# The last batch in three parts: the first query tile as one part of all four head groups

### What does this kernel compute?

```python
def block(x):                       # x (32, 256, 128)
    xn = layernorm(x)
    s = attn(xn)
    g = silu(ffn(xn))
    return x + s * g

def attn(x, ...):                   # 16 heads of 8, S = 256
    xn = layernorm(x) * ln1_g + ln1_b
    q, k, v = split(xn @ in_proj_w.T + in_proj_b)       # per head
    scores = q @ k.T / sqrt(8) + causal_mask(rel_pos)   # -inf above the diagonal
    o = softmax(scores) @ v
    x = x + o @ out_w.T + out_b
    xm = layernorm(x) * ln2_g + ln2_b
    return x + relu(xm @ w1.T + b1) @ w2.T + b2         # hidden 512

def ffn(x, ...):
    xp = x shifted by one position, zero first
    r = sigmoid((mu_r * x + (1 - mu_r) * xp) @ W_r.T)
    k = (mu_k * x + (1 - mu_k) * xp) @ W_k.T
    return r * (square(relu(k)) @ W_v.T)
```

### What does the change do?

The last batch is cut into three parts. Parts 0 and 1 stay; the third part holds tile 0 for all four groups, with four units, and four blocks of 128 columns in each score bank. VectorE, which repeats the subtraction for one head slot of the last part from the score bank, now does it for four blocks instead of two. The middle block of the third batch is evicted by VectorE instead of ScalarE, ahead of the heads of tile 1, and its statistics stand between the row maxima of the third part. TensorE makes the value products of the third batch and its attention output between two pairs of units, both value products of tile 1 behind part 1, turns the middle block between the third and fourth unit of the last part, and makes the value products of tile 0 ahead of the attention output of tile 1. ScalarE places its subtractions for part 1 between the exponentials of part 0.

```diff
--- before.py
+++ after.py
@@ -48,9 +48,9 @@
 UNITS = 3
 
 
-PARTS = 4
+PARTS = 3
 BIG_PARTS = 2
-PART_UNITS = (4, 4, 2, 2)
+PART_UNITS = (4, 4, 4)
 QUERY_ORDER = (1, 0)
 
 SQUARE = 32
@@ -258,8 +258,7 @@
 
             if m < BIG_PARTS:
                 return [(2 * m + w, 1, slice(w * SEQ, (w + 1) * SEQ)) for w in range(2)]
-            first = 2 * (m - BIG_PARTS)
-            return [(first + w, 0, slice(w * TILE, (w + 1) * TILE)) for w in range(2)]
+            return [(grp, 0, slice(grp * TILE, (grp + 1) * TILE)) for grp in range(GROUPS)]
 
         def part_columns(m):
             return part_tiles(m)[-1][2].stop
@@ -504,7 +503,6 @@
             part_less_max(2)
             power2(LATE)
             norm2(LATE)
-            part_less_max(3)
             residual(LAST)
             without_down(LATE)
             for k, t in enumerate(QUERY_ORDER):
@@ -709,20 +707,18 @@
             exponentiate(g, 2)
             part_less_max(0, 3)
             hidden(1, 1)
-            for m in range(1, PARTS - 1):
-                for i in range(PART_UNITS[m - 1]):
-                    part_exponentiate(m - 1, i)
-                part_less_max(m, 2)
-                part_less_max(m, 3)
-                if m == 1:
-                    tanh_y(1)
-            m = PARTS - 1
-            part_exponentiate(m - 1, 0)
-            part_less_max(m, 2)
-            part_exponentiate(m - 1, 1)
-            take_middle(LATE)
-            part_exponentiate(m, 0)
-            part_exponentiate(m, 1)
+            part_exponentiate(0, 0)
+            part_exponentiate(0, 1)
+            part_less_max(1, 2)
+            part_exponentiate(0, 2)
+            part_exponentiate(0, 3)
+            part_less_max(1, 3)
+            tanh_y(1)
+            for i in range(PART_UNITS[1]):
+                part_exponentiate(1, i)
+            part_less_max(2, 2)
+            for i in range(PART_UNITS[2]):
+                part_exponentiate(2, i)
             hidden(LATE, 0)
             hidden(LATE, 1)
             tile_middle(0, QUERY_ORDER[0])
@@ -865,6 +861,12 @@
                 ins.then_inc(s_mv2, 1)
                 dve.wait_ge(s_mv2, b + 1)
                 nc.vector.tensor_scalar(lnb[:, 0], mv2[:, :, 1], EPS, None, ALU.add).then_inc(s_var2, 1)
+
+            def take_middle(b):
+                dve.wait_ge(s_x2Tps, b + 1)
+                dve.wait_ge(s_upps, 2 * b)
+                nc.vector.tensor_scalar(xmT[:], bank[MIDDLE_BANK[b]][:, 0:SEQ], col(C_G2), col(C_L2), ALU.mult,
+                                        ALU.add).then_inc(s_xmT, 1)
 
             def part_row_max(m, j):
 
@@ -1017,6 +1019,8 @@
             for m in range(PARTS):
                 for j in range(GROUP):
                     part_row_max(m, j)
+                    if m == 2 and j == 1:
+                        middle_stats(LATE)
                 if m == 0:
                     product(1)
                 if m == 1:
@@ -1025,9 +1029,8 @@
                     turn_back(LATE)
                     gates(1)
                     gate_down(1)
-                if m == 2:
-                    middle_stats(LATE)
             part_less_max(PARTS - 1, 3)
+            take_middle(LATE)
             tile_heads(0, QUERY_ORDER[0])
             tile_stats(0, QUERY_ORDER[0])
             tile_heads(1, QUERY_ORDER[1])
@@ -1253,36 +1256,20 @@
                     if cols.stop == part_columns(m):
                         ins.then_inc(s_part, 1)
 
-                if m == PARTS - 1:
-
+                for tile in part_tiles(m):
                     for j in range(GROUP):
-                        for tile in part_tiles(m):
-                            product(j, *tile)
-                else:
-                    for tile in part_tiles(m):
-                        for j in range(GROUP):
-                            product(j, *tile)
+                        product(j, *tile)
 
             def turn_part(m, i):
                 ps = claim(f"psB{i % 2}", (s_pprob, first_unit(m) + i + 1))
-                if m < BIG_PARTS:
-                    if i < 2:
-                        pe.wait_ge(s_pless01, m + 1)
-                    else:
-                        pe.wait_ge(s_pless23, 2 * m + i - 1)
-                elif i == 0:
+                if i < 2:
                     pe.wait_ge(s_pless01, m + 1)
-                elif m < PARTS - 1:
-                    pe.wait_ge(s_pless23, 2 * m + 2)
+                elif m == PARTS - 1 and i == 3:
+                    pe.wait_ge(s_pagain3, 1)
                 else:
-                    pe.wait_ge(s_pless23, 2 * m + 1)
-                    pe.wait_ge(s_pagain3, 1)
+                    pe.wait_ge(s_pless23, 2 * m + i - 1)
                 for n in range(GROUP):
-                    if m < BIG_PARTS:
-                        block = part_score(m)[:, i, n * TILE:(n + 1) * TILE]
-                    else:
-                        block = part_score(m)[:, 2 * i + n // 2, n % 2 * TILE:(n % 2 + 1) * TILE]
-                    ins = turn(ps[:, n * TILE:(n + 1) * TILE], block)
+                    ins = turn(ps[:, n * TILE:(n + 1) * TILE], part_score(m)[:, i, n * TILE:(n + 1) * TILE])
                 ins.then_inc(s_pturned, 1)
 
             def weigh_tile(k, t, u):
@@ -1290,13 +1277,13 @@
                 ps = claim("psQ", (s_theads, k + 1)) if u == 0 else bank["psQ"]
                 pe.wait_ge(s_v, PAIRS)
                 for gg in range(2):
-                    m = u if t else BIG_PARTS + u
+                    m = u if t else BIG_PARTS
                     pe.wait_ge(s_pprob, first_unit(m + 1))
                     for kt in range(t + 1):
                         for j in range(GROUP):
                             o = ps[ROWS * j:ROWS * (j + 1), 0:SEQ].rearrange("p (n u q) -> p n u q", u=2, q=SQUARE)
-                            at = gg * SEQ + kt * TILE if t else j % 2 * SEQ + gg * TILE
-                            pr = part_prob(m, j if t else j // 2)[:, at:at + TILE].rearrange("p (n q) -> p n q", q=SQUARE)
+                            at = gg * SEQ + kt * TILE if t else (2 * u + gg) * TILE
+                            pr = part_prob(m, j)[:, at:at + TILE].rearrange("p (n q) -> p n q", q=SQUARE)
                             ins = nc.tensor.matmul(o[:, :, u], vst[:, LAST, kt, group_heads(2 * u + gg)[j], :], pr,
                                                    start=(gg == 0 and kt == 0), stop=(gg == 1 and kt == t),
                                                    skip_group_check=True)
@@ -1406,27 +1393,31 @@
             turn_scores(g, 2)
             up(1, 1)
             mix_y(1)
-            for m in range(1, PARTS):
-                part_scores(m)
-                for i in range(PART_UNITS[m - 1]):
-                    turn_part(m - 1, i)
-                if m == 1:
-                    weigh_values(2 * LATE + 1)
-                    down_half(1, 0)
-                    down_half(1, 1)
-                if m == 2:
-                    attend(LATE)
-                    weigh_tile(0, 1, 0)
-                if m == 3:
-                    weigh_tile(0, 1, 1)
-                    turn_middle(LATE)
-
-            turn_part(PARTS - 1, 0)
+            part_scores(1)
+            turn_part(0, 0)
+            turn_part(0, 1)
+            weigh_values(2 * LATE + 1)
+            turn_part(0, 2)
+            turn_part(0, 3)
+            down_half(1, 0)
+            down_half(1, 1)
+            part_scores(2)
+            turn_part(1, 0)
+            turn_part(1, 1)
+            attend(LATE)
+            turn_part(1, 2)
+            turn_part(1, 3)
+            weigh_tile(0, 1, 0)
+            weigh_tile(0, 1, 1)
+            turn_part(2, 0)
+            turn_part(2, 1)
+            turn_part(2, 2)
+            turn_middle(LATE)
+            turn_part(2, 3)
             up(LATE, 0)
-            turn_part(PARTS - 1, 1)
-            tile_attend(0, 1)
             weigh_tile(1, 0, 0)
             weigh_tile(1, 0, 1)
+            tile_attend(0, 1)
             up(LATE, 1)
             tile_attend(1, 0)
             tile_turn(0, 1)
```

### Where does the old version spend its time?

The page is one execution under the profiler, slowest core; times in us unless marked ns, Lnnn a source line. Parts: engine busy times, 40 slices in busy tenths (PEclk is TensorE's granted clock), DMA queues, the critical chain, the costliest instruction groups (busy, mean ns, idle before and its releaser), DMA issues. The chain is left out here.

```text
span 97.7 us, 2849 instructions; the slowest of 8 cores (96.5 to 97.7 us)
## 1 busy us (share of the span) xinstructions
PE 89.6 (92%) x963; PEld 67.8 (69%) x963; DVE 76.0 (78%) x385; ACT 65.5 (67%) x150; POOL 66.8 (68%) x92
## 2 busy tenths in 40 slices
PE   5978798999999999999999999999899899898880
PEld 1326577776776779677776896879669786758780
DVE  4476999998996849999999788874859769585561
ACT  6024497889886967878968784678985577455520
POOL 7739589899451959894797797709891719941740
PEclk9999999999999999999999999999999999999999
DMA  2798998100000000000000000000020100000012
GB/s 57 123 167 215 338 302 323 44 0 0 3 7 0 0 0 10 0 0 0 3 7 0 0 0 10 0 0 0 0 60 0 54 3 7 0 0 0 3 51 64
DMA packets 3359, 4.52 MB, mean 46 GB/s; under 512 B 272, under 2 KB 2448, under 8 KB 3344
## 3 DMA queue, kind: packets, MB, share of 16 engines
q1 hardware_dynamic: 3344, 4.34, 16.1%
HBM read 3.81 MB, written 0.52 MB: 44 GB/s over the span
## 5 line engine op out<-in xcount | busy, mean ns | idle before, releaser
L806 DVE CUSTOM_DVE_ANT_0 score<-psS,relA 128x128 f32<-128x128 f32 x96 | 27.6, 351 | 3.5 <-PE psS L1157 3.5
L392 POOL TENSOR_TENSOR score<-negmax,score 128x256 f32<-128x256 f32 (+1 forms) x24 | 19.3, 826 | 8.2 <-DVE negmax L806 8.2
L588 ACT ACTIVATE prob<-psB 128x512 f32<-128x512 f32 x36 | 20.2, 593 | 6.3 <-PE psB L1057 6.3
L1057 PE MATMUL psB<-cst,score 128*128 128x128 f32 x144 | 20.9, 280 | 0.2
L1057 PEld LDWEIGHTS psB<-cst,score 128*128 128x128 f32 x144 | 15.6, 141 | 6.4 <-issue 4.9
L580 ACT ACTIVATE score<-score,negmax 128x128 f32<-128x128 f32 (+1 forms) x40 | 15.5, 450 | 3.7 <-DVE negmax L806 3.6
L873 DVE CUSTOM_DVE_ANT_0 late<-psS,relA 128x256 f32<-128x256 f32 (+1 forms) x32 | 9.2, 354 | 1.9 <-PE psS L1251 1.8
L620 ACT ACTIVATE prob<-psB 128x512 f32<-128x512 f32 x12 | 6.7, 594 | 4.7 <-PE psB L1057 4.7
L1194 PE MATMUL psQ<-prob,vst 128*32 128x256 f32 (+1 forms) x192 | 9.0, 329 | 0.0
L1152 PE MATMUL psS<-kM,qT 32*128 32x128 f32 x96 | 8.3, 321 | 0.8 <-DVE score L818 0.4
L369 POOL TENSOR_TENSOR kM<-kT,cst 128x1024 f32<-128x1024 f32 (+1 forms) x4 | 7.2, 1789 | 2.4 <-ACT kT L547 2.4
(11 more groups left out here) (165 smaller groups left out, 177.2 us busy)
## 6 DMA issues: line engine op xcount, KB each, us to landing
relA<-in_rel_qk SPq DMA_DIRECT2D x3, 512.0 KB, 9.5
cst<-in_consts SPq DMA_DIRECT2D x1, 704.0 KB, 10.5
xin<-in_x SPq DMA_DIRECT2D x4, 128.0 KB, 5.8
relA<-in_rel_qk SPq DMA_DIRECT2D x2, 256.0 KB, 7.3
out<-yo SPq DMA_DIRECT2D x3, 128.0 KB, 1.9
cst<-in_consts SPq DMA_DIRECT2D x1, 256.0 KB, 9.1
cst<-in_consts SPq DMA_DIRECT2D x1, 200.5 KB, 4.5
out<-yo SPq DMA_DIRECT2D x2, 64.0 KB, 1.6
```

The costliest lines, as they stand in the source:

```text
L392: ins = nc.gpsimd.tensor_tensor(rows, top, rows, ALU.subtract)
L588: nc.scalar.activation(prob[:, g % HELD, i], bank[f"psB{i % 2}"][:], ACT.Exp).then_inc(s_prob, 1)
L806: ins = nc.vector.tensor_tensor_reduce(out=score[:, g % 2, j, keys], in0=bank[f"psS{j}"][:, keys], in1=relA[:, n % HEADS, SEQ - (t + 1) * ...
L1057: return nc.tensor.transpose(dst, src, ident)
```

### What were the times without the change?

| | |
|---|---|
| time, median of 3 runs | 99.17 us (99.14 to 99.36) |
| the profiled execution | 99.59 us |
| its span on the slowest core | 97.7 us |
| granted TensorE clock, 40 slices | 9 (90% or more) in each |
| PE busy | 89.6 us (92%) |
| PE weight loads | 67.8 us (69%) |
| VectorE (DVE) busy | 76.0 us (78%) |
| ScalarE (ACT) busy | 65.5 us (67%) |
| GpSimd (POOL) busy | 66.8 us (68%) |
| exponential of one unit of the last batch (L620, 128x512) | 0.594 us mean, x12 |
| half of the up projection of the third batch (L1224), in the chain of waits | 0.87 us |
| row maximum of the last batch (L873, with other forms) | 0.354 us mean, x32 |

### What did the forecast say?

No engine is full near the end; one chain through the last batch bounds the kernel. Tile 1's output comes 1.1 us late, less 0.15 for closer transposes: +0.95, so 100.1 us, range 99.1 to 100.9.

### Faster or slower?

Run time stayed within half a per cent, up by 0.49%.

The changed kernel takes 99.70 us (median of 13 runs, 99.41 to 102.95) against 99.31 us (99.11 to 101.54, 13 runs) of the kernel before beside it. The ratio is 1.0049, with a 95% interval of 1.0026 to 1.0072: slower by about half a microsecond. One of the 13 runs of each kernel (102.95 and 101.54 us) was in a slower state of the chip and, like its kind in the experiments, is left out of the ratios and of the counts of cores. The result is on the forecast side and inside the forecast range, but it is half of the forecast +0.95 us, and it does not come from where the forecast saw it.

The account below looks back on a forecast made before the run.

Parts of the forecast that it names:

- the forecast side: Whole kernel: slower than the kernel before, chance 0.77, against 0.14 faster and 0.09 within 0.2%.
- the delay that the forecast counted on: Near the end: attention output of tile 1 reaches VectorE near 86.65 us instead of 85.55, 1.1 us late.
- when the second value products of tile 1 end: TensorE, last batch: near 81.4 us and not 82.45, as eight transposes no longer stand ahead of them.
- the 2.8 us: From those products to tile 1's heads: three turnings to about 83.3 us, middle transposes and eviction, heads at about 84.2.
- The value products of tile 0 ahead of the output of tile 1: TensorE near the end: 1.27 us of value products, now first, help hold that output until about 86.4 us.
- the rest of the chain has no slack: Behind the output of tile 1: chain unchanged, nothing to give the 1.1 us delay back.
- the strongest way to the other side: Turnings and middle block come over a microsecond earlier, output of tile 1 at 85.2 us, kernel 98.8 us; faster had chance 0.14.

### Why the forecast side was right and the reasons for it were not

**Main cause.** On balance the new order of work costs nothing at the end: when the output of tile 0 reaches VectorE, the changed kernel is 0.04 us ahead. The half microsecond (ratio 1.0049, 1.0026 to 1.0072) is two side effects. The first is a pause of VectorE of 0.35 us between the statistics and the aggregation of tile 0, on all eight cores, which went away when eight waits on a semaphore that had long fired shifted VectorE's list. The second is a TensorE that idles for 1.73 us instead of 0.55 ahead of the output of tile 0. On the one core that was traced with a fall, the lower clock follows it and costs 0.68 us; 8 of 96 cores have a mean clock below 0.99, and the time is that of the slowest core. With the idle time filled by six throw-away products and eight waits put where VectorE idles, the changed order took 99.26 us beside 99.33, a ratio of 0.9988 (0.9961 to 1.0015), with none of 96 cores below the full clock and the last gating at 26.72 us against 26.71. The idle time filled alone gave 1.0013 (0.9990 to 1.0035), eight waits alone 1.0030 (0.9998 to 1.0062). That the two together make the loss is shown; how it splits between them is not, since these intervals overlap. That the side came out as forecast is luck: the delay that the forecast counted on did not reach the end, and neither side effect was in it.

**The step that failed: when the second value products of tile 1 end.** The prediction let them end 1.05 us earlier, the time of the eight transposes that no longer stand ahead of them. They ended 2.41 us earlier: 11.71 us behind VectorE's product of the second pair of batches (an event ahead of all that the change moves) against 14.12. So the output of tile 1 came 0.18 us late and not 1.1. Of the 1.36 us that the sum lacked, 0.57 came before the stretch: TensorE started the scores of the third part at 6.24 us instead of 6.81, since the value products of the third batch no longer stood behind two units that waited for their banks. About 0.4 us came between two pairs of units of the second part, where TensorE had waited 0.25 us for ScalarE and now does the third batch's attention output. The other 0.4 us came from merging. From the start of one row to the start of the next, two lots of scores took 0.66 and 0.67 us and take 1.11 us as one; two value products took 1.02 and 1.08 us and take 1.95 us as one. The lengths of the rows say more than that: 0.73 and 0.75 us became 1.17, and 1.08 twice became 1.95, since a row reaches over the start of the next. So adding the lengths of neighbouring rows overstates what TensorE needs.

**The steps that held.** From the end of those products to the heads of tile 1 the prediction counted 2.8 us (three turnings, the wait for ScalarE, middle transposes and eviction); it took 2.89. From the measured starting point the 2.8 us give +0.1 us for the heads of tile 1; +0.19 was measured, +1.45 forecast. So the late middle block eats what the reordering wins, and no more. The value products of tile 0 ahead of the output of tile 1 do cost, as forecast: with the output put first, the last gating came 0.58 us earlier (26.44 us) and the ratio was 0.9968 (0.9933 to 1.0002).

**A step that was wrong as well: that the rest of the chain has no slack.** The +0.18 us with which the output of tile 1 came did not arrive at the heads of tile 0, which started at 18.42 us against 18.45. In the kernel before those heads waited for the value products of tile 0; in the changed kernel the products are long done. That wait, 0.13 us behind tile 1's statistics, was slack; with a closer start behind those statistics it took the whole delay.

**What the prediction called the strongest way to the other side** was that the middle block comes forward by over a microsecond. It came forward by 0.4 us (14.14 us against 14.55 for its eviction), and the second value products by 2.4, but the output of tile 1 was held by TensorE's order and by the four units, so no gain was left.

**What the prediction did not see: the clock.** The granted clock had been full in all 40 slices, and nothing was asked about idle TensorE time. In the trace that shows a fall, 1.73 us of idle time stood ahead of it (from 1.00 over 0.88 to 0.50, and 0.76 in the stretch from 90 to 92 us). Over the two kernels with that idle time 17 of 184 cores lost clock; over the three kernels in which it was filled, none of 288; in the kernel before, with 0.55 us, 12 of 440, at places that no trace here shows. Two other kernels with 0.55 and 0.56 us (one wait more in the kernel before; output of tile 1 first) had 1 of 88 and 2 of 80. So the long idle time goes with more falls and filling it took them away; it is not their only source. The Trainium skill, "TensorE: Matmul & The Clock Gate", Part 1, describes a gate between the two levels that a lack of activity closes, and says that the same kernel can meet it at another phase from run to run. The trace agrees with both: the level is 0.50, and in one execution core 4 falls while core 5, with the same idle time, does not.

**What stays open: what the pause is.** It went away in all three kernels with eight more waits in VectorE's list and stayed in both changed kernels without them (idle time filled; output of tile 1 first), so it does not come from the aggregation's data. One wait more in the kernel before did not bring it (0.40 us from statistics to aggregation, ratio 0.9998), but that wait does not give the aggregation the changed kernel's place: 440 of VectorE's recorded instructions and waits stand ahead of it there, 443 in the changed kernel.

The Trainium skill, "Runtime: NRT & Kernel Launch", "Instruction fetch mechanics", says that each engine's instructions are fetched in blocks while it runs and that this is mostly hidden. The traces hold such transfers, and one of 8,192 bytes moves with VectorE's list. In the three kernels with the pause it starts 0.64 to 0.97 us behind the start of the aggregation of tile 0, on all eight cores. In the kernel before and the one with a single wait more it starts 1.30 to 1.37 us behind it; in the three kernels with eight waits more, 0.24 to 0.55 us ahead of it. Here it is on core 1 in the changed kernel, the kernel before and the changed kernel with eight waits ahead of the middle block, whose aggregations start at 88.85, 88.74 and 88.40 us (busy time of the engines in a quarter of a microsecond, granted clock, DMA share, GB/s; 33 GB/s are those 8,192 bytes):

```profile
89.50:89.75 0.25, 0.17 (x2) 0.00 (x0) 0.00 (x0) 0.25 (x2) 0.25 (x1) 1.00 0.13 33
```

```profile
90.00:90.25 0.25, 0.00 (x0) 0.01 (x1) 0.25 (x2) 0.13 (x1) 0.04 (x1) 1.00 0.13 33
```

```profile
87.75:88.00 0.25, 0.25 (x4) 0.25 (x4) 0.22 (x1) 0.15 (x1) 0.00 (x0) 1.00 0.13 33
```

On core 1 the pause ends 0.65 us ahead of the transfer. If the same 0.65 us held in the other two, which is an estimate, their lists would come to a new block at about 89.4 and 87.2 us, where VectorE waits for GpSimd (0.67 us) and just ahead of its wait for TensorE (0.41 us), so that a pause would cost little or nothing. No run shows that the fetch makes the pause. Four more recorded waits in the kernel before would put its aggregation at the changed kernel's place and would test it.

### What carries over to other kernels?

When work is moved ahead or behind on TensorE, count a run of like matmuls as one piece, and add times from start to start and not lengths of rows; look for the waits that fall away ahead of the stretch as well as in it. Before moving work out of a thin stretch near the end, read TensorE's idle time there: a gap that costs nothing on the chain can cost the clock on some core, and the slowest core is the time. When two versions are level in their order and differ by a few tenths, compare the gaps between neighbouring instructions of one engine before explaining the difference by the order.

### What did the runs show of the hardware?

- With 1.73 us of idle TensorE in the program, 17 of 184 cores had a mean clock below 0.99, with 0.68 us lost on the traced one; six throw-away bf16 products (1.46 us) in the gap brought that to none of 288 and cost no time.
- VectorE paused for 0.35 us beyond the usual 0.10 between two dependent instructions, at the same instruction on all eight cores of three kernels, and eight waits on a fired semaphore earlier in its list took it away. An 8,192-byte instruction transfer moved with VectorE's list: 0.64 to 0.97 us behind that instruction with the pause, 0.24 to 0.55 us ahead of it with the eight waits.
- Waits on a semaphore that has fired are not free. Eight of them ahead of 0.76 us of idle time delayed the next step by 0.19 us; ahead of 1.20 us of idle time elsewhere, by 0.10 us.
